# Transposing a tile's inner rows by VectorE blocks and a trip through DRAM instead of on TensorE

**Profile.** One profiled execution on the slowest core, in us unless ns is written; L12 is line 12 of the kernel. 1 busy time (PEld: TensorE's weight loads), 2 busy tenths in 40 slices (PEclk: granted clock), 3 DMA queues, 4 the chain that ended last, 5 costly groups with the idle time before them and its releaser, 6 DMA issues.

```text
span 1058.4 us, 22064 instructions
## 1 busy us (share of the span) xinstructions
PE 933.6 (88%) x5142; PEld 788.0 (74%) x5143; DVE 481.8 (46%) x1498; ACT 443.4 (42%) x929; POOL 408.2 (39%) x446
## 2 busy tenths in 40 slices
PE   4788778688941999999999999999999999999995
PEld 3677667567730888888888888888888888887884
DVE  3777778778745333333333333333333333333331
ACT  4465746556433333333333333333333333333332
POOL 0156555645654233333333333333333333333333
PEclk9655655665555999999999999999999999999997
DMA  3244444543245133333333333333333333333332
GB/s 101 90 166 168 164 141 141 184 146 131 102 144 175 34 54 51 52 53 50 50 50 50 50 52 54 50 52 53 50 50 50 50 51 55 51 47 53 50 56 26
DMA packets 55461, 84.79 MB, mean 80 GB/s; under 512 B 7681, under 2 KB 43522, under 8 KB 55170
## 3 DMA queue, kind: packets, MB, share of 16 engines
q0 software_dynamic: 25584, 35.08, 19.6%
q1 hardware_dynamic: 29842, 49.35, 15.4%
HBM read 39.59 MB, written 44.80 MB: 80 GB/s over the span
## 4 chain that ended last, share of the span: by engine, by line
PE 60%; DMA 4%; issue 3%; ACT 0%; POOL 0%; SPq 0%; ACTq 0%; DVE 0%; POOLq 0%
PE z L1025 14%; PE z L1027 11%; PE z L1026 11%; PE bank L1043 6%; PE bank L1042 6%; PE bank L1044 6%; PE bank L1033 5%; DMA out<-y,idw 3%; PE bank L1009 3%; DMA xg<-sorted_rows 1%; ACT y L968 0%; SPq L910 0%; POOL out L930 0%; ACT ht L960 0%; ACTq L963 0%
## 5 line engine op out<-in xcount | busy, mean ns | idle before, releaser
L930 POOL DMA_INDIRECT out<-y,idw x135 | 210.2, 1557 | 147.7 <-ACT y L968 118.4
L1025 PE MATMUL z<-gate_up_hi,xg_t 128*128 x540 | 225.7, 418 | 15.2 <-issue 10.6
L991 DVE TENSOR_TENSOR h<-h,z 128x512 f32<-128x512 f32 x135 | 92.8, 687 | 314.5 <-ACT h L956 309.4
L1027 PE MATMUL z<-gate_up_hi,xg_t 128*128 x540 | 212.8, 394 | 0.0
L1026 PE MATMUL z<-gate_up_lo,xg_t 128*128 x540 | 211.7, 392 | 0.0
L956 ACT ACTIVATE h<-z 128x512 f32<-128x512 f32 x135 | 80.7, 598 | 288.9 <-PE bank L1033 286.0
L1042 PE MATMUL bank<-down_hi,ht 128*128 x540 | 163.9, 304 | 1.8 <-DVE ht L994 1.6
L363 POOL DMA_INDIRECT sorted_rows<-rows,pos x128 | 129.2, 1009 | 93.7 <-DVE pos L702 59.6
L920 POOL COPY idw<-xg 128x9 int32<-128x9 int32 x135 | 25.8, 191 | 336.6 <-DMA out<-y,idw 325.7
L1043 PE MATMUL bank<-down_lo,ht 128*128 x540 | 153.0, 283 | 0.0
L1044 PE MATMUL bank<-down_hi,ht 128*128 x540 | 152.9, 283 | 0.0
(11 more groups left out here) (136 smaller groups left out, 1294.0 us busy)
## 6 DMA issues: line engine op xcount, KB each, us to landing
xg<-sorted_rows SPq DMA_DIRECT2D x135, 132.5 KB, 2.1
x<-x_in SPq DMA_DIRECT2D x16, 512.0 KB, 4.1
out<-x SPq DMA_DIRECT2D x16, 512.0 KB, 2.7
gate_up_raw<-gate_up_in SPq DMA_DIRECT2D x12, 512.0 KB, 5.0
down_raw<-down_in SPq DMA_DIRECT2D x12, 256.0 KB, 5.6
out<-y,idw POOLq DMA_INDIRECT x135, 3.8
sorted_rows<-rows,pos POOLq DMA_INDIRECT x128
gate_up_raw<-gate_up_in SPq DMA_DIRECT2D x2, 1024.0 KB, 6.0
```

The lines of the kernel that those rows point to most:

```text
L930: eng.indirect_dma_start(out, bass.IndirectOffsetOnAxis(idw[:, (u - 2) % 4, 0:1].bitcast(u32), 0), y[:, u % 2], None, compute_op=ALU.add). ...
L991: V.tensor_tensor(h[:], h[:], gates[u % 2][1], ALU.mult).then_inc(h_done, 1)
L1025: T.matmul(bank, xg_t[:, u % 2, 0, c], hi[:, w], start=c == 0, stop=False)
L1027: last = T.matmul(bank, xg_t[:, u % 2, 1, c], hi[:, w], start=False, stop=c == DC - 1)
```

**Timings so far.**

| | before |
|---|---|
| time, median of 2 runs | 1060.8 us (1060.26 to 1061.35) |
| profiled execution, its time / its span | 1060.42 us / 1058.4 us |
| TensorE busy over the span | 933.6 us (88%) |
| VectorE, ScalarE, GpSimd busy over the span | 481.8, 443.4, 408.2 us |
| 0 to 370 us: TensorE busy, granted clock, share of the transfer engines | 272.0 us, 0.64, 0.40 |
| 700 to 1000 us: TensorE busy, granted clock, share of the transfer engines | 292.9 us, 1.00, 0.33 |
| 128 scatters to the sorted list on GpSimd (L363) | mean 1009 ns each |

**Reference program.**

```python
x = x + _L0_attn_ref(_layernorm(x), W1, b1, W2, b2, W3, b3, A)
x = x + _L0_ffn_ref(_layernorm(x), router_kernel_DE, gating_EDF, up_EDF, down_EFD)

def _L0_ffn_ref(x, ...):              # D, F, E = 256, 512, 8; TOP_K = 2
    probs = softmax(x @ router_kernel_DE)
    weights, indices = top_k(probs, 2);  norm_weights = softmax(weights)
    act  = silu(einsum('BSD,EDF->BSEF', x, gating_EDF))
    fuse = act * einsum('BSD,EDF->BSEF', x, up_EDF)
    down = einsum('BSEF,EFD->BSED', fuse, down_EFD)
    return einsum('BSED,BSE->BSD', down, full_weights)
```

**Patch.** VectorE transposes `h` by 32x32 blocks into `h_blocks`, one transfer stores that to DRAM, and four transfers load it back so that the blocks come to the right partitions. ScalarE and VectorE then split it from SBUF (`h_moved`) instead of from PSUM, one slot later. The inner columns come out in another order, so the rows of the down weights are reordered to match, outside the kernel. The scratch memory for GpSimd's transfer descriptors is set to 4096 bytes.

```diff
+    h_rows = nc.dram_tensor("h_rows", (2, P, F), f32, kind="Internal").ap()
+    h_blocks = place("h_blocks", [P, F], f32)
+    h_moved = place("h_moved", [P, 2, Q, FC, B], f32)
...
 @block.sync, slot:
+                    if u >= 3:
+                        b = (u - 3) % 2
+                        if u >= 5:
+                            wait_apart(eng, hl_done, k - 4)
+                        wait_apart(eng, blocks_done, k - 2)
+                        eng.dma_start(h_rows[b], h_blocks[:]).then_inc(h_out[b], 16)
+                        wait_apart(eng, h_out[b], 16 * moved_count(u, j, 3))
+                        for a in range(Q):
+                            eng.dma_start(h_moved[a * B:(a + 1) * B, b].rearrange("p i c s -> p i (c s)"),
+                                          h_rows[b, :, a * P:(a + 1) * P]
+                                          .rearrange("(i r) e -> r i e", r=B)).then_inc(moved[b], 16)
...
 @block.scalar, slot:
+                    if u >= 2:
+                        b = u % 2
+                        eng.wait_ge(moved[b], 16 * Q * moved_count(u, j, 2))
+                        need(eng, down_done, k - 2)
+                        A.activation(chunks_of(0), h_moved[:, b], ACT.Copy).then_inc(hh_done, 1)
                     if u < TILES:
                         eng.wait_ge(gate_done, k + 1)
-                        need(eng, th_done, k)
+                        need(eng, blocks_done, k)
                         A.activation(h[:], gates[u % 2][0], ACT.Silu).then_inc(act_done, 1)
-                    if 1 <= u <= TILES:
-                        eng.wait_ge(th_done, k)
-                        need(eng, down_done, k - 1)
-                        A.activation(ht[:, 0].rearrange("p c n -> p (c n)"), hbank, ACT.Copy).then_inc(hh_done, 1)
...
 @block.vector, slot:
+                    if u >= 2:
+                        eng.wait_ge(hh_done, k - 1)
+                        V.tensor_tensor(chunks_of(1), h_moved[:, u % 2], chunks_of(0).bitcast(f32),
+                                        ALU.subtract).then_inc(hl_done, 1)
                     if u < TILES:
                         eng.wait_ge(act_done, k + 1)
                         eng.wait_ge(up_done, k + 1)
                         V.tensor_tensor(h[:], h[:], gates[u % 2][1], ALU.mult).then_inc(h_done, 1)
-                    if 1 <= u <= TILES:
-                        eng.wait_ge(hh_done, k)
-                        V.tensor_tensor(ht[:, 1].rearrange("p c n -> p (c n)"), hbank,
-                                        ht[:, 0].rearrange("p c n -> p (c n)").bitcast(f32),
-                                        ALU.subtract).then_inc(hl_done, 1)
+                        if u >= 1:
+                            eng.wait_ge(h_out[(u - 1) % 2], 16 * moved_count(u, j, 1))
+                        eng.wait_ge(h_done, k + 1)
+                        V.transpose(h_blocks[:], h[:]).then_inc(blocks_done, 1)
...
 @block.tensor, slot:
-                    if 1 <= u <= TILES:
-                        eng.wait_ge(h_done, k)
-                        need(eng, hl_done, k - 1)
-                        for c in range(FC):
-                            last = T.transpose(hbank[:, c * P:(c + 1) * P], h[:, c * P:(c + 1) * P], ident[:])
-                        last.then_inc(th_done, 1)
...
-    nc = bacc.Bacc("TRN2", target_bir_lowering=False, num_devices=1)
+    nc = bacc.Bacc("TRN2", target_bir_lowering=False, num_devices=1,
+                   dynamic_dma_scratch_size=4096)
```

More of the change, by code:

```diff
@@ L29 @@
 DUMP = TOKENS
+B = 32
+Q = P // B
 EARLY = 6
@@ L204, in moe_program @@
         dve_own = sem("dve_own")
-        passed = {nc.gpsimd: sem("pool_passed"), nc.vector: sem("dve_passed")}
+        passed = {nc.gpsimd: sem("pool_passed"), nc.vector: sem("dve_passed"), nc.sync: sem("sp_passed")}
         pad_row = sem("pad_row")
@@ L873, in moe_program @@
         h_done = sem("h_done")
-        th_done = sem("th_done")
+        blocks_done = sem("blocks_done")
+        h_out = [sem(f"h_out{i}") for i in range(2)]
+        moved = [sem(f"moved{i}") for i in range(2)]
         hh_done = sem("hh_done")
@@ L896, in add_count, with moved_count, chunks_of @@
             return 2 * (j + (q // 4)) + q % 4 // 2 + 1
-        xbank, hbank, ybank = psum[4], psum[5], psum[6]
+        xbank, ybank = psum[4], psum[6]
+        def moved_count(u, j, n):
+            q = u % 4 - n
+            return 2 * (j + (q // 4)) + q % 4 // 2 + 1
+        def chunks_of(part):
+            return ht[:, part].rearrange("p c (i s) -> p i c s", s=B)
         gates = [(z[:, 0], z[:, 1]), (z[:, 2], z[:, 3])]
@@ L905, in slot @@
                 def slot(k, u, j):
[L906 to L913, removed]
+                    if u < TILES:
+                        if u >= 2:
+                            eng.wait_ge(tx_done, k - 1)
+                            eng.wait_ge(ids_kept, k - 1)
+                        row = eng.value_load(table[0:1, 1, bass.ds(k, 1)], min_val=0, max_val=DUMMY)
+                        eng.dma_start(xg[:, u % 2], sorted_rows[bass.ds(row, P), :]).then_inc(load_row[u % 2], 16)
+                    if u >= 3:
[9 more added lines that the diff above has]
+                                          .rearrange("(i r) e -> r i e", r=B)).then_inc(moved[b], 16)
+                run_tiles(eng, slot, 3)
             @block.gpsimd
@@ L991, in slot @@
                         V.tensor_tensor(h[:], h[:], gates[u % 2][1], ALU.mult).then_inc(h_done, 1)
-                    if 1 <= u <= TILES:
-                        eng.wait_ge(hh_done, k)
-                        V.tensor_tensor(ht[:, 1].rearrange("p c n -> p (c n)"), hbank,
-                                        ht[:, 0].rearrange("p c n -> p (c n)").bitcast(f32),
-                                        ALU.subtract).then_inc(hl_done, 1)
+                        if u >= 1:
+                            eng.wait_ge(h_out[(u - 1) % 2], 16 * moved_count(u, j, 1))
+                        eng.wait_ge(h_done, k + 1)
+                        V.transpose(h_blocks[:], h[:]).then_inc(blocks_done, 1)
                 low_x(0, 0)
-                run_tiles(eng, slot, 1)
+                run_tiles(eng, slot, 2)
             @block.tensor
@@ L1062, in chunks, with blocks @@
         return a.reshape(*lead, P, n * width)
+    def blocks(a):
+        a = np.asarray(a)
+        return a.reshape(E, Q, FC, B, D).swapaxes(1, 2).reshape(E, F, D)
     w = np.concatenate([L0_attn_W1, L0_attn_W2, L0_attn_W3], axis=0)
@@ L1070 @@
         "gate_up_in": np.concatenate([chunks(L0_ffn_kernel_gating_EDF, DC), chunks(L0_ffn_kernel_up_EDF, DC)], axis=-1),
-        "down_in": chunks(L0_ffn_kernel_down_EFD, FC),
+        "down_in": chunks(blocks(L0_ffn_kernel_down_EFD), FC),
     }
     arrays = {name: np.ascontiguousarray(a) for name, a in arrays.items()}
-    nc = bacc.Bacc("TRN2", target_bir_lowering=False, num_devices=1)
+    nc = bacc.Bacc("TRN2", target_bir_lowering=False, num_devices=1,
+                   dynamic_dma_scratch_size=4096)
     args = [nc.dram_tensor(name, a.shape, mybir.dt.from_np(a.dtype), kind="ExternalInput").ap()
```

**Estimate beforehand.** TensorE was taken to set the pace in the tile stage: 0.35 us less on each of 135 tiles gives about 47 us back, 1013 us, plus some 7 us for colliding transfers, about 1020 us; 8 in 10 between 1006 and 1115 us.

**Outcome.** Run time went up by 18.3%.

The kernel after takes 1254.41 us (median of 2 runs, 1254.21 to 1254.62) against 1060.8 us before: the ratio is 1.1825, with a 95% interval of 1.1774 to 1.1876. It is slower by 194 us, or 1.43 us for each of the 135 tiles, so that a tile takes about 6.6 us instead of 5.19 us.

What follows compares the result with a forecast made beforehand.

Steps and rivals of the forecast that it cites:

- must fit in two tiles, 9.7 us: Tile stage: a tile's loop through ScalarE and VectorE, 8.6 to 9.6 us, was said to just fit in two tiles.
- The length of the trip: Tile stage, through DRAM: a 256 KB store of 2.4 us, then four 64 KB loads of 3 to 4 us.
- the 0.5 us put in for semaphores: Tile's loop from product to down matmuls: 0.5 us for semaphores, within the estimated 8.6 to 9.6 us.
- The strongest way to the other side: Store and loads take 9 us instead of 6: loop 12 us, a tile 6 us, about 1170 us; no separate chance.
- The allowance of 7 us for transfers that collide: Tile stage: some 7 us added for new transfers colliding with the adds to the output.
- The gain on TensorE: Tile stage: inner-row transposes leave TensorE, 0.35 us a tile, about 47 us over 135 tiles if TensorE stays the limit.
- The full step: Tile stage: the whole 0.35 us saved on TensorE, a tile taking 4.84 us instead of 5.19 us.
- a lesser risk: First stage: smaller scratch memory for GpSimd's transfers may hold up the 128 scatters; no size or separate chance given.

**Why the prediction was wrong.**

The prediction said 1020 us, faster, within 1006 to 1115 us; the kernel took 1254.41 us.

- The main cause of the 194 us is SyncE's program. It carries out the trip through DRAM for one tile after the other: it issues a store, waits until it has landed, issues four loads and then handles the next row load. One round takes 6.65 us by the trace, from 700 to 1000 us the chain of waits of the changed kernel holds nothing else, and finished blocks stand for 3.0 us before SyncE stores them. With only the row load moved to ScalarE's queue the kernel took 1142.96 us (111 us less), with only three of the four issues taken away and all bytes kept 1099.47 us (155 us less), and with all issues kept and only a quarter of the loads' bytes 1239.68 us (15 us less). The gain with the row load moved is not the handling of that load alone: SyncE's wait for the store fell too, from 2.7 to 1.6 us a tile.
- The step that failed is the sentence that the loop through the trip (product, block transpose, store, loads, copy, subtraction) "must fit in two tiles, 9.7 us". That holds for a chain that passes from engine to engine, where two tiles can be under way. It does not hold for the part that stands in one engine's program: SyncE has one tile under way, and its round must fit in one tile, 4.84 us. The prediction added up durations and never added up the work of the engine that issues them: four issues of 0.43 us, the wait, the register load, the row load.
- The length of the trip was sized nearly right: from 803.25 us, where the store is issued, to 809.58 us, where the copy reads the loaded blocks, is 6.3 us, and the prediction had 5.4 to 6.4 us. Within it the store alone took 3.1 us where 2.4 us were estimated. The block transpose took 0.71 us as forecast, the copy 0.63 us and the subtraction 0.69 us. Only the 0.5 us put in for semaphores has no row behind it.
- The strongest way to the other side was named with the wrong mechanism. It wanted a trip of 9 us; the trip was 6.3 us, and the kernel was slower still than the 1170 us that it gave.
- The allowance of 7 us for transfers that collide was far too small for what stands behind SyncE. GpSimd waits for each add to land. Beside the new transfers an add took 4.2 us instead of 3.8 us in the changed kernel, where SyncE hid it, and 4.7 us when SyncE was relieved, which then held a tile at 5.8 us. With plain writes in place of the adds in the kernel with the row load on ScalarE (the sum into the output left out) the time fell from 1142.96 us to 1045.83 us, and TensorE set the pace again. Of the variants that keep the adds none came below the 1060.8 us of the kernel before; the only one that leaves nothing out took the 1142.96 us.
- The gain on TensorE was real but over-sized: 47 us was forecast. In that kernel with plain writes, where nothing else held TensorE for long, 14 to 19 us were left (one run of 1045.83 us, against 1059.8 to 1065.3 us for the kernel before), or 0.10 to 0.14 us a tile instead of 0.35. The full step was reached in some tiles, such as one of 4.84 us (835.33 to 840.17 us), but others took 5.07 us, with more idle time ahead of the first gate and the first down matmul.
- The smaller scratch memory for GpSimd's transfers, named as a lesser risk, cost nothing: a scatter took 1008 ns against 1009 ns, and the first stage is unchanged.

The Trainium skill, page "DMA: Bandwidth & Descriptors", section "Two DMAs through the same engine are not ordered", asks that a transfer which reads what an earlier one wrote be issued only after a wait for the earlier one's semaphore. The changed kernel does so, and no run here left the wait out. In its trace SyncE waits 121.4 us for the store in the 300 us from 700 us, 2.7 us a tile.

The same page, section "Issuing engines are not separate DMA queues", says that issuing from several engines saves only the sequencer's time to start a transfer, and calls that time usually small beside the transfer. One issue agrees with that: 0.43 us, for a load that landed after 2.7 us in the kernel with the row load moved. But four issues in a row take 1.74 us of SyncE's round. And moving one transfer to a second queue brought 111 us, 0.8 us a tile, more than its 0.37 us of issue, so there the measurement differs: the register load and waits before it left SyncE as well, and the store landed sooner.

Still open: why one load of 256 KB left the kernel slower than four of 64 KB once the adds were plain writes (1066.73 against 1045.83 us, one run each), and why the same store landed after 3.1 us in the changed kernel but let the loads start 2.1 to 2.3 us after it where SyncE was relieved. One row load issued about 0.6 us ahead of the store on the same queue may be a part of it: where it stands there, in the changed kernel, the one with a quarter of the loads' bytes and the one with a single load, SyncE waits 2.7, 2.6 and 2.0 us a tile for the store; in the four kernels with the row load on ScalarE's queue it waits 1.6 to 1.7 us. No run separated this from the other changes.

**What to carry to other kernels.**

When a change adds transfers, add up the round of the engine that issues them, issues, waits and register work, and compare it with one tile; a pipeline of two tiles across engines doesn't help a program that finishes one tile before it starts the next. A wait for a store to land is best kept on a queue that has nothing else to do meanwhile; here that was tried only by moving the row load away, not by moving the wait. And look for transfers that another engine waits for one at a time (here GpSimd's adds): before the change GpSimd waited 0.8 us a tile for the rows to add, 45.8 us in the 58 tiles from 700 us, and once SyncE was relieved the later landing of the adds used that slack up.

**What the runs showed of the hardware.**

- The cost of issuing a transfer on SyncE hardly depends on its size: 0.43 us for a load of 64 KB in 128 pieces, 0.42 us for one of 16 KB in 32 pieces, 0.37 us for one of 256 KB in 512 pieces, 0.34 us for the store of 256 KB. Four loads in a row took 1.74 us of 64 KB each and 1.71 us of 16 KB each.
- An add to the output by an indirect transfer lands after 3.8 us in the kernel before, 4.2 us in the kernel after and 4.7 us with the row load on ScalarE's queue, at shares of the transfer engines of 0.33, 0.51 and 0.56 from 700 to 1000 us; a plain write of the same rows lands after 2.6 us at a share of 0.51. The landing does not follow the share alone: with one load instead of four the add took 4.3 us at a share of 0.60.
